# A fused adaLN block on eight cores: gate and constant rows made on chip, two buffers for late modulation slices, whole steps in attention

### Which function is being tuned?

```python
mod = (_silu(L0_c) @ L0_wmod).reshape(L0_c.shape[0], 6, 1, -1)
sa, ca, ga, sb, cb, gb = (mod[:, 0], mod[:, 1], mod[:, 2], mod[:, 3], mod[:, 4], mod[:, 5])
ga = (2 * (ga >= 0) - 1) * jnp.maximum(jnp.abs(ga), 0.25)      # gb likewise
h = _layernorm(x, axis=-1) * (1 + ca) + sa
x = x + ga * _L0_attn_ref(h, L0_attn_w_qkv, L0_attn_b_qkv, L0_attn_w_out, L0_attn_b_out)
h = _layernorm(x, axis=-1) * (1 + cb) + sb
x = x + gb * _L0_ffn_ref(h, ...)
```

### What does the change do?

The gates: instead of a store of `gates` to DRAM and a broadcast load, ScalarE writes diagonal tiles (identity times one gate column), TensorE multiplies them by ones, and ScalarE copies the two resulting rows to `gate_rows`, the second one already scaled. The constant rows of `k_st`: instead of one transfer of `minus_unit`, GpSimd writes all four rows of one head with -64 in a memset after each of its low halves. The rows of the queries are then placed by four activations that multiply with a column of the identity, so that the other three rows of a head are zero. The late slices of wmod go to two buffers, the second in the space of the last value tiles; their loads and sums are moved. 22 and 22 units of the maxima lie in chunks 3 and 4, before 26 and 18. In attention all four heads' scores of a step are issued together, then the two weighted parts.

```diff
-    UNITS_IN = {2: EARLY[:H + HG], 3: EARLY[H + HG:H + HG + 26], 4: EARLY[H + HG + 26:]}
+    UNITS_IN = {2: EARLY[:H + HG], 3: EARLY[H + HG:H + HG + 22], 4: EARLY[H + HG + 22:]}
...
-    LATE_AT = {(0, KT + 2): 0, (OWN, KT - 2): 1, (2, KT): 2, (3, KT): 3}
+    LATE_AT = {(2, 0): 0, (2, KT): 1, (3, 2): 2, (3, KT + 1): 3}
...
-        mod_late = at("mod_late", "late", 0, [P, KT, D])
+        mod_late = [at("mod_late0", "late", 0, [P, KT, D]), at("mod_late1", "values", 24576, [P, KT, D])]
...
+        gate_diag = at("gate_diag", "ht", 0, [P, 2, KT, P])
...
-                if e == OWN:
-
-                    sp.dma_start(k_st[ROWM:STACK, :, :], io["minus_unit"]).then_inc(stack_rows_loaded, 16)
...
-            sp.dma_start(io["gate_row"].rearrange("g (f p) -> p g f", p=P), gates[:, :, :],
-                         allow_slow_non_contiguous=True).then_inc(gate_out, 16)
...
-            sp.wait_ge(gate_out, 16)
-            sp.dma_start(gate_rows[:, :, :].rearrange("p g d -> p (g d)"),
-                         io["gate_row"].rearrange("g d -> (g d)").partition_broadcast(P)).then_inc(gates_loaded, 16)
...
-                    pool.wait_ge(gates_loaded, 16)
+                    pool.wait_ge(gates_placed, 2)
...
+            def constant_row(h):
+
+                pool.wait_ge(h_lo_done, h + 1)
+                nc.gpsimd.memset(k_st[ROWM:STACK, h, :].bitcast(F32), MINUS_PAIR).then_inc(stack_rows_set, 1)
+                pool.wait_ge(stack_rows_set, h + 1)
...
                 for f in range(KT):
                     low_h(e, f)
+                    constant_row((e - 1) * KT + f)
...
             def load_late(n):
-                if n:
-
-                    act.wait_ge(late_used, n)
-                act.dma_start(mod_late[:, :, :], io["wmod"][MODS_LATE[n]].rearrange("f p k -> p f k")).then_inc(late_loaded, 16)
+                if n == 1:
+                    act.wait_ge(qk_ready, (OWN + 1) * KT)
+                if n > 1:
+                    act.wait_ge(late_used, n - 1)
+                act.dma_start(mod_late[n % 2][:, :, :], io["wmod"][MODS_LATE[n]].rearrange("f p k -> p f k"))\
+                   .then_inc(late_loaded[n % 2], 16)
...
-                nc.scalar.copy(q_st[ROWM:STACK, g * HG:(g + 1) * HG, :],
-                               row_bank(g)[ROWM:STACK, 0:R].rearrange("p (j r) -> p j r", j=1).to_broadcast([HG, HG, R]))\
-                  .then_inc(rows_placed, 1)
+                for j in range(HG):
+                    nc.scalar.activation(q_st[ROWM:STACK, g * HG + j, :], row_bank(g)[ROWM:STACK, 0:R], ACT.Copy,
+                                         scale=ident[ROWM:STACK, ROWM + j:ROWM + j + 1]).then_inc(rows_placed, 1)
+
+            def spread_gates(g):
+
+                act.wait_ge(mods_ready, 6)
+                act.wait_ge(h_lo_done, (NE - 1) * KT)
+                for f in range(KT):
+                    nc.scalar.activation(gate_diag[:, g, f, :], ident[:, :], ACT.Copy, scale=gates[:, g, f:f + 1]).then_inc(gate_spread, 1)
+
+            def keep_gates():
+                for g in range(2):
+                    act.wait_ge(gate_rows_ready, g + 1)
+                    act.wait_ge(parts_out[KT - 2 + g], 16 * NE)
+                    nc.scalar.activation(gate_rows[:, g, :], tp_ps[g][:, :], ACT.Copy, scale=(1.0, F16_SHIFT)[g]).then_inc(gates_placed, 1)
...
-            load_late(0)
...
                         if n == 0:
-                            load_late(1)
+                            load_late(0)
...
-                    if (e, n) == (2, 1):
-                        load_late(2)
+                    if (e, n) == (2, 0):
+                        load_late(1)
...
+                    if e == NE - 1 and n < 2:
+                        spread_gates(n)
...
                     copy_values(e, n)
+                    if (e, n) == (2, 1):
+                        load_late(2)
+                    if (e, n) == (NE - 1, 1):
+                        keep_gates()
...
-                    dve.wait_ge(gates_loaded, 16)
-                    nc.vector.tensor_scalar(gate_rows[:, 1, :], gate_rows[:, 1, :], F16_SHIFT, None, ALU.mult).then_inc(gate_scaled, 1)
...
+            def gates_to_rows(g):
+                pe.wait_ge(gate_spread, (g + 1) * KT)
+                nc.tensor.matmul(tp_ps[g][:, :], ones[:, :], gate_diag[:, g, :, :].rearrange("p f q -> p (f q)"),
+                                 start=True, stop=True).then_inc(gate_rows_ready, 1)
...
                     project(e, n, units_at(e, n))
+                    if e == NE - 1 and n > 1:
+                        gates_to_rows(n - 2)
...
-                scores(u, (0, 1))
-                if u >= LAG:
-                    weighted(u - LAG, 0, values_done)
+                scores(u, range(HG))
                 maxima(late_unit(u))
                 if place == ROWS_AT and g + 1 < NG:
                     turn_maxima(g + 1)
-                scores(u, (2, 3))
                 if u >= LAG:
+                    weighted(u - LAG, 0, values_done)
                     weighted(u - LAG, 1, sums_done)
```

More of the change, by code:

```diff
@@ L9 @@
+import struct
 from contextlib import ExitStack
@@ L39 @@
 M_UNIT = 64.0
+MINUS_PAIR = struct.unpack("<f", struct.pack("<2e", -M_UNIT, -M_UNIT))[0]
 F16_SHIFT = 2.0 ** 14
@@ L241, in adaln_rows @@
         bias_loaded, tables_loaded, c_loaded = sem("bias_loaded"), sem("tables_loaded"), sem("c_loaded")
-        mod_loaded, late_loaded = [sem(f"mod_loaded{n}") for n in range(len(MOD_LOADS))], sem("late_loaded")
+        mod_loaded, late_loaded = [sem(f"mod_loaded{n}") for n in range(len(MOD_LOADS))], [sem(f"late_loaded{n}") for n in range(2)]
         w_loaded = [sem(f"w_loaded{n}") for n in range(4)]
@@ L245, in adaln_rows @@
         masks_loaded = sem("masks_loaded")
-        stack_rows_loaded = sem("stack_rows_loaded")
+        stack_rows_set = sem("stack_rows_set")
         ident_set, ones_set, consts = sem("ident_set"), sem("ones_set"), sem("consts")
@@ L251, in adaln_rows @@
         late_used = sem("late_used")
-        gate_out, gates_loaded = sem("gate_out"), sem("gates_loaded")
+        gate_spread, gate_rows_ready, gates_placed = sem("gate_spread"), sem("gate_rows_ready"), sem("gates_placed")
         stats_done, mv_done, sd_done = sem("stats_done"), sem("mv_done"), sem("sd_done")
@@ L279, in adaln_rows @@
         b_loaded, gab_done, x1_loaded, bias_added = sem("b_loaded"), sem("gab_done"), sem("x1_loaded"), sem("bias_added")
-        gate_scaled, sc_done = sem("gate_scaled"), sem("sc_done")
+        sc_done = sem("sc_done")
         prod_ready, x1_done = sem("prod_ready"), sem("x1_done")
@@ L655, in copy_values @@
                 act.wait_ge(v_ready, t + 1)
+                if t == ST - TC:
+                    act.wait_ge(late_used, len(MODS_LATE))
                 nc.scalar.copy(v[:, t, :], v_ps[t % 2][:, :]).then_inc(v_evac, 1)
@@ L876, in late_sum @@
                 if f == 0:
-                    dve.wait_ge(late_loaded, 16 * (n + 1))
-                modulation_sum(MODS_LATE[n], f, mod_late, c_keep[:, :])
+                    dve.wait_ge(late_loaded[n % 2], 16 * (n // 2 + 1))
+                modulation_sum(MODS_LATE[n], f, mod_late[n % 2], c_keep[:, :])
             def late_modulation(n):
@@ L1075, in _ @@
                     nc.vector.tensor_copy(sc[:, :], sc16[:, :]).then_inc(sc_done, 1)
-                    dve.wait_ge(gates_loaded, 16)
-                    nc.vector.tensor_scalar(gate_rows[:, 1, :], gate_rows[:, 1, :], F16_SHIFT, None, ALU.mult).then_inc(gate_scaled, 1)
                 if u == GAB_AT:
                     dve.wait_ge(b_loaded, 16)
+                    dve.wait_ge(gates_placed, 2)
                     nc.vector.tensor_tensor(gab[:, :], gab[:, :], gate_rows[:, 0, :], ALU.mult).then_inc(gab_done, 1)
@@ L1145, in _ @@
                     low_hidden(n - 1)
-            dve.wait_ge(gate_scaled, 1)
+            dve.wait_ge(gates_placed, 2)
             for t in range(RT):
@@ L1264, in turn_maxima @@
                 pe.wait_ge(max16_done, g + 1)
+                if g == 0:
+                    pe.wait_ge(gates_placed, 2)
                 if g:
-                    pe.wait_ge(rows_placed, g)
+                    pe.wait_ge(rows_placed, HG * g)
                 if g > 1:
@@ L1306, in scores @@
                 if u % PAIRS_K == 0 and 0 in heads:
-                    pe.wait_ge(rows_placed, g + 1)
+                    pe.wait_ge(rows_placed, HG * (g + 1))
                     if g == 0:
-                        pe.wait_ge(stack_rows_loaded, 16)
+                        pe.wait_ge(stack_rows_set, H)
                         pe.wait_ge(qk_lo_done, NE * KT)
@@ L1442 @@
     x = a["L0_attn_x"].reshape(S, D)[:, fo]
-    minus = np.zeros((HG, H, S), np.float16)
-    for h in range(H):
-        minus[h % HG, h, :] = -M_UNIT
     shared = {
@@ L1453 @@
         "b_out": a["L0_attn_b_out"][fo],
-        "minus_unit": minus,
         "packed_gu": np.tile(gu, (1, NIB, 1)),
@@ L1475 @@
           for k, v in maps[0].items()}
```

(2 more changed lines are left out.)

### What did one profiled run look like?

One profiled execution on the slowest core, in us unless ns is written; L12 is line 12 of the kernel. 1 busy time (PEld: TensorE's weight loads), 2 busy tenths in 40 slices (PEclk: granted clock), 3 DMA queues, 4 the chain that ended last, 5 costly groups with the idle time before them and its releaser, 6 DMA issues.

```text
span 312.7 us, 6037 instructions; the slowest of 8 cores (306.1 to 312.7 us)
## 1 busy us (share of the span) xinstructions
PE 265.2 (85%) x2312; PEld 178.5 (57%) x2312; DVE 214.7 (69%) x461; ACT 158.3 (51%) x338; POOL 107.2 (34%) x103
## 2 busy tenths in 40 slices
PE   5699999793999999999988816269998999699992
PEld 3577779562665666566545403125665578468781
DVE  3697861872468889589687311797989786787764
ACT  4475687153411454311127513318897763687763
POOL 1045126003200033013124100947655540497760
PEclk9899999799599999999999975859999899999998
DMA  7999689598660771515845859433335500000001
GB/s 158 315 324 299 200 187 291 148 224 95 169 186 0 210 217 48 183 40 170 183 177 5 65 60 279 166 94 75 107 112 130 92 20 0 3 0 2 1 0 67
DMA packets 30486, 39.88 MB, mean 128 GB/s; under 512 B 3957, under 2 KB 19189, under 8 KB 30454
## 3 DMA queue, kind: packets, MB, share of 16 engines
q1 hardware_dynamic: 26328, 32.13, 40.6%
q10 hardware_dynamic: 4130, 7.37, 10.0%
HBM read 34.25 MB, written 5.25 MB: 126 GB/s over the span
## 4 chain that ended last, share of the span: by engine, by line
PE 34%; DMA 27%; DVE 14%; POOL 7%; issue 6%; SPq 6%; ACT 4%; POOLq 0%; ACTq 0%; DVEq 0%
PE bank L1237 8%; PE bank L1220 8%; DMA mod_late<-in_wmod 8%; DMA gate_row<-gates 7%; PE bank L1341 6%; DMA w_stage<-in_w_qkv 6%; PE bank L1255 5%; POOL gsum L566 5%; DMA packed_sb<-in_packed_gu 4%; PE bank L1317 3%; DVE packed_sb L956 2%; DVE packed_sb L959 2%; SPq L366 2%; PE bank L1369 2%; DVE stats L833 2%
## 5 line engine op out<-in xcount | busy, mean ns | idle before, releaser
L740 ACT ACTIVATE prob<-bank 128x496 f32<-128x496 f32 (+7 forms) x128 | 42.6, 404 | 34.8 <-PE bank L1317 33.8
L1317 PE MATMUL bank<-q_st,k_st 100*128 100x240 f16 (+15 forms) x256 | 28.7, 233 | 12.9 <-issue 10.2
L934 DVE TENSOR_REDUCE max_part<-bank 128x1 f32<-128x512 f32 x48 | 30.9, 684 | 12.3 <-PE bank L1255 12.1
L483 POOL TENSOR_TENSOR w_gu_sb<-packed_sb,unit 128x704 f16<-128x704 f16 x16 | 22.7, 1422 | 47.7 <-DVE packed_sb L959 47.7
L1255 PE MATMUL bank<-k_st,q_st 96*64 96x512 f16 x160 | 27.7, 403 | 6.2 <-DVE max_part L934 5.1
L1341 PE MATMUL bank<-prob,v 128*32 128x256 f32 (+15 forms) x512 | 24.0, 305 | 8.5 <-DVE prob L1052 8.5
L1317 PEld LDWEIGHTS bank<-q_st,k_st 100*128 100x128 f16 x256 | 15.7, 99 | 26.8 <-issue 14.6
L656 ACT COPY v<-bank 128x512 f32<-128x512 f32 x16 | 9.4, 586 | 42.0 <-PE bank L1237 42.0
L650 ACT ACTIVATE parts<-bank,bias_col 128x512 f16<-128x512 f32 (+1 forms) x20 | 12.9, 643 | 32.0 <-PE bank L1220 26.8
L522 POOL TENSOR_TENSOR ha_lo<-ht,ha_hi 128x512 fp32r<-128x512 f32 x10 | 13.3, 1337 | 36.1 <-ACT ha_hi L641 36.0
L1052 DVE TENSOR_TENSOR prob<-prob,bank 128x128 f32<-128x128 f32 x32 | 9.1, 284 | 22.9 <-ACT prob L740 22.7
(11 more groups left out here) (156 smaller groups left out, 644.7 us busy)
## 6 DMA issues: line engine op xcount, KB each, us to landing
k_st<-k_parts SPq DMA_DIRECT2D x48, 128.0 KB, 3.1
packed_sb<-in_packed_gu SPq DMA_DIRECT2D x16, 352.0 KB, 6.0
mod_late<-in_wmod ACTq DMA_DIRECT2D x4, 1024.0 KB, 12.0
k_parts<-parts SPq DMA_DIRECT2D x16, 256.0 KB, 3.5
xs<-in_x ACTq DMA_DIRECT2D x3, 1024.0 KB, 13.1
packed_sb<-in_packed_dn SPq DMA_DIRECT2D x11, 256.0 KB, 3.0
w_stage<-in_w_qkv SPq DMA_DIRECT2D x2, 1024.0 KB, 16.0
mod_first<-in_wmod SPq DMA_DIRECT2D x3, 512.0 KB, 9.4
```

Of the source, the lines that this page charges most:

```text
L483: nc.gpsimd.tensor_tensor(w_gu[:, k, p * PW:(p + 1) * PW], values_of(n, PW), unit14[:, :].to_broadcast([P, PW]), ALU.mult).then_inc(decode ...
L740: nc.scalar.activation(prob[:, u % SLOTS, j, 0:seen(m)], sc_ps[i % SB_BANKS][:, 0:seen(m)], ACT.Exp, scale=HD ** -0.5).then_inc(prob_ready, 1)
L934: nc.vector.reduce_max(out, ps[:, :], X).then_inc(mx_free, 1)
L1317: last = nc.tensor.matmul(sc_ps[i % SB_BANKS][:, b * (R - a):b * (R - a) + R - a - b * RK], k_st[0:STACK, h, kt * P:(kt + 1) * P], q_st[0: ...
```

### How long did it take before?

| what | value |
|---|---|
| median of 3 runs (range) | 315.96 us (315.79 to 317.44) |
| profiled execution, time / span | 314.44 us / 312.7 us |
| PE busy | 265.2 us (85%) |
| DVE busy | 214.7 us (69%) |
| ACT busy | 158.3 us (51%) |
| POOL busy | 107.2 us (34%) |
| DMA moved | 39.88 MB, mean 128 GB/s |

### What happened to the run time?

Change in run time: -8.3%.

| what | before | after |
|---|---|---|
| median of 6 runs | 317.40 us | 292.13 us |
| ratio, 95% interval | | 0.9169, 0.9095 to 0.9243 |
| profiled execution, time / span | 314.44 / 312.7 us | 292.32 / 290.5 us |
| PE busy | 265.2 us (85%) | 257.6 us (89%) |
| DVE busy | 214.7 us | 210.6 us |

The kernel is faster by 8.3%, 25 us. In some executions of every kernel the cores of one die take over 1% longer than those of the other; ratios here and further on compare executions without that, save that the kernel with the store issued early had none in five, and the kernel with half steps put back one in four. A direct way to see where the time went is to cut the profiled execution at two events in every core: the first exponential of attention, and the first matmul with w_out. The table gives medians of the eight cores of one profiled execution each.

What follows compares the result with a forecast made beforehand. Idle TensorE time in three stretches before the feed-forward part was to shrink: 16 (attention) + 5 (front) + 1 (whole steps) - 2 (added work) = 20 us, from 315.96 to 296 us, range 287 to 304 us.

Steps and rivals of the forecast that it cites:

- Attention, counted as 16 us: Early attention: without both gate-row transfers, 16 of 23.6 us return, since VectorE's decoding must still be done.
- the 23.6 us of idle time and lost clock: TensorE from 180 to 220 us: 17.8 us idle and about 5.8 us lost to a granted clock of 0.74.
- one chain: Early attention: 21.79 us gate store holds SyncE's issues, packed weights 7.76 us more; GpSimd, VectorE's cut, TensorE queue behind.
- The front, counted as 5 us: Before attention: two buffers for late modulation slices and sums a chunk later cut VectorE's waits, gaining 5 us.
- 9.92 and 14.09 us: Front: chain times read as VectorE's waits on late modulation slices, holding up statistics and halves of queries and keys.
- Whole steps, counted as 1 us gained: Attention: half the switches between score and weighted matmuls, but scores reach ScalarE in bursts; 1 us gained.
- Added work, counted as 2 us: Two f32 gate matmuls of 512 columns cost 2 us with waits; memsets fall on an idle GpSimd.
- The strongest way to the other side: Scores wait for exponentials, memsets delay low halves, decoding fills freed time: ends near 319 us; slower given 0.02.

### Why was the prediction right, and where its steps were not?

**The main cause.** The gate rows' way through DRAM, and in it the element-wise store: with the gate rows alone put back through DRAM, the changed kernel went from a ratio of 0.9169 to 0.9755 of the kernel before (18.4 us of 314.3), and attention took 90.5 us instead of 71.8. With the gate rows alone made on chip, the kernel before went to 0.9571 (13.5 us), and attention took 69.5 us instead of 90.9. The whole change gave 25 us; the forecast was 20, at 296 us, and the median was 292.13 us. Putting back the gates, the constant rows or the late slices costs 18.4, 5.5 and 4.1 us, in sum 28.0 us, near the 26.1 us that the ratio makes of 314.3. That the gates alone gave only 13.5 us fits the front of that execution, where VectorE waited longer for the late slices and the last transpose came 4.8 us later than in the kernel before.

**Attention, counted as 16 us.** The place and the transfer were right, the size too small and the way of the harm incomplete (next paragraph). Attention gained 19.1 us in the whole change. The estimate held back a third of the 23.6 us of idle time and lost clock because VectorE still had to decode. That decoding fitted beside the matmuls: with gates on chip alone TensorE was busy 37.6 us of 40 between 180 and 220 us while VectorE did 32.5 us of work.

**How the gate store did its harm.** The prediction had one chain: SyncE's later issues stand behind the store, so the packed weights come late, then VectorE's cut, then TensorE. In the kernel before this holds for one of two gaps of TensorE: SyncE issued the packed weights 24.5 us after the store (at 189.50 us), and a gap of 8.26 us ends with the cut. The other gap, 9.42 us, has no wait on data and began 16 us into the store. It comes with the gates' way through DRAM: the longest such gap was 8.4 to 10.3 us over the eight cores before and 2.6 to 7.9 us with the gates put back through DRAM. After the change seven cores have none and one has 4.0 us. What TensorE lacked in it stays open. The store also slowed what was issued behind it in SyncE's queue, w_out to 23.6 us and x to 24.5 us (7.7 and 8.4 us after the change). When the store was issued some 40 us earlier, with SyncE free of a wait for it, attention fell to 73.5 us, but the last chunk's keys took 18.9 us to leave and attention began 14.6 us later (168.3 us against 153.8). So a wait of SyncE is not needed for the harm: 4 KB in 1024 pieces delay the transfers behind them by themselves. That they would delay a transfer of another queue no run shows. The Trainium skill, "DMA: Bandwidth & Descriptors", section "Rules for kernel authors", says that a strided last dimension becomes one descriptor per element. The trace agrees: the page counts 3957 packets under 512 B before and 2897 after, 1060 fewer, about the 1024 gates, and 3953 with the gates put back through DRAM.

**The front, counted as 5 us.** The size was nearly right, 6.1 us at the first exponential, but by luck: the step behind it had half of the cause. It ascribed all to the late wmod slices and counted the constant rows only as memsets, an added cost. It also took 9.92 and 14.09 us, the times of two transfers in the chain, for waits of VectorE, whose waits for the slices were 9.6 us in that core. With the late slices and their units of maxima put back alone the kernel lost 4.1 us (ratio 0.9299). With the constant rows' transfer put back in place of the memsets it lost 5.5 us (ratio 0.9345), and the last transpose came 6.6 us later. The transfer moves 256 KB into four partitions; the store of keys behind it took 13.6 us in place of 4.4 until its data could be loaded, and TensorE waited 3.9 to 7.8 us over the eight cores for the stacked operands. The two causes also meet. The late slice that runs beside the constant transfer landed in up to 18.3 us before and up to 19.9 us with the gates alone changed, but in at most 9.7 us with the late slices put back and the constant transfer gone. So part of the wait that the prediction laid to the single buffer very likely came from this transfer; no run has both causes back in the changed kernel. The Trainium skill, "DMA: Bandwidth & Descriptors", section "Why a DMA increments its semaphore by 16 and not by 1", says that a transfer takes the largest number of engines, up to 16, that divides the outermost dimension of both sides, which is 4 here. A queue that is blocked in four of its 16 lanes fits the 13.6 us, but no run here counts the engines of that one transfer.

**What the front gave back.** The last transpose came 9.8 us earlier, the first exponential only 6.1. The stretch between grew from 46.1 to 49.9 us: 1.0 to 1.7 of it are the gates (48.9 us with them undone, 47.8 us with them alone) and 0.9 the late slices' part (49.0 us with that undone), where four more units of maxima lie in the last chunk. The rest, 1.2 to 1.9 us, stays open; the four activations in place of one copy are not it, since with the one copy and the constant transfer put back the stretch took 50.2 us.

**Whole steps, counted as 1 us gained.** Missed. With half steps put back attention took 70.7 us in the median core, against 71.8. The 10.2 us of "issue" (idle with no wait on data) before the score matmuls of the kernel before, which may look like the price of switching, went with the store: with gates on chip alone, and half steps, the longest such gap of the eight cores was 1.6 us.

**Added work, counted as 2 us.** About right: the gate matmuls are four records of 592 ns, 2.4 us, and the stretch with them grew by 1.0 to 1.7 us. The memsets (16 of 948 ns, 15.2 us) lie on GpSimd, and the front gained in spite of them.

**The strongest way to the other side** (scores waiting for exponentials, low halves late, decoding filling the time) did not come. TensorE waited for exponentials 6.8 us in attention after the change against 2.6 before, and 1.0 us for a low half; both are small beside 19 us.

**The feed-forward part** grew by 1.1 us (56.3 to 57.4), which the forecast left out; from 8 to 24 us after the first matmul with w_out the granted clock was 0.89 after where it had been 1.00, in the slowest cores, with TensorE partly idle in both. Why it fell was not tested.

### What carries over to other kernels?

Price a transfer by its packets and by how many partitions it reaches, not by its bytes: 4 KB element by element took 21.8 us and delayed a megabyte behind it to 24 us. Moving such a transfer here moved most of the delay with it; a few matmuls and copies (2.4 us of TensorE here) that do away with it are cheap. And a wait shown at one operand may belong to another transfer: look at what stood ahead of it in the queue before giving the gain to the wait's own tile.

### What did the runs show of the hardware that was not expected?

- An engine can stop for 8.4 to 10.3 us, in all eight cores, with no releaser in the profile, while small packets fill the transfer engines: in the 22 us of the store, 1423 packets carried 0.85 MB at a 67% share, in the slowest core. After the change TensorE's matmuls in attention have no "issue" wait in seven cores and one of 4.0 us in the eighth. What stops the engine is not shown.
- The store of 4 KB stayed slow when issued early: 21.8 us beside attention and 20.6 us beside the last chunk in the slowest cores, 11.4 to 20.6 us over the eight cores there.
- A transfer into four partitions on SyncE's queue seems to delay a transfer of ScalarE's queue too: the 1 MB slice beside it took 8.3 to 18.3 us over the eight cores before and 7.4 to 19.9 us with the gates alone changed, but 6.0 to 9.7 us with that transfer gone. Two of the eight cores with the gates alone changed were as fast as without it (7.4 and 7.7 us).
- VectorE's decode instructions took 1.5 us each while GpSimd worked beside them (198.07 to 202.6 us in the kernel before; the one at 197.28 us took 0.75 us) and 0.5 to 0.6 us in the same kernel at 179.3 us with GpSimd idle. The gate row's scaling took 1.62 us there and 0.41 us in the kernel with the store early. The bunching of work after the stall so seems to have made itself longer; no run tests it.
